# Filler products before and behind the first transposes, more of them in two later gaps, and three constant copies moved behind the first statistics

### What does this kernel compute?

```python
h = emb_table[x] + pe                                   # (4, 1024, 256)
a = layernorm(h)
h = h + attn(a)                                         # retention block
h = h + ffn(layernorm(h))                               # mixture of experts

def attn(x):
    xn = ln(x, norm1_w, norm1_b)
    q, k, v = xn @ wq + bq, xn @ wk + bk, xn @ wv + bv  # 16 heads of 16
    ret = (q @ k.T * hd ** -0.5 * Dmat) @ v             # Dmat: causal decay
    x = x + (silu(xn @ wg + bg) * group_norm(ret)) @ wo + bo
    u, g = split(ln(x, norm2_w, norm2_b) @ w_in + b_in)
    return x + silu(u) * g @ w_out + b_out

def ffn(xt):
    top_w, top_i = top_k(softmax(xt @ gate_w + gate_b), 2)
    xe = zeros((32, 308, 256)).at[top_i, place].add(xt) # place: running count, drop beyond 308
    ye = gelu(xe @ w1 + b1) @ w2 + b2
    return weighted sum of the two rows of ye of each token
```

### What was edited?

VectorE's copies of `strict`, `tokf` and `two_ones`, with the two waits around them, move from ahead of the first additions to behind the first group's statistics. TensorE gets 15 filler products ahead of the first transposes and 5 behind them; in the first step 5 in place of 2 behind the transposes of the next group; and 19 in place of 14 between the last step and the experts.

```diff
@@ dve
             dve.memset(vz[:, :, :], 0.0).then_inc(strict_set, 1)
-            dve.wait_ge(in_small, 16 * 5)
-            dve.tensor_copy(strict[:, :], const[:, K_STRICT:K_IOTA]).then_inc(strict_set, 1)
-            dve.tensor_copy(tokf[:, :], tok0).then_inc(strict_set, 1)
-            dve.tensor_tensor(two_ones[:, :], const[:, K_ID + P - 1:K_ID + P], const[:, K_ID + P - 2:K_ID + P - 1],
-                              ALU.add).then_inc(strict_set, 1)
-            dve.wait_ge(consts_set, 4)
...
             for j in range(J):
                 last = dve.bn_aggr(mv_h[:, j, :], st_h[:, j, :])
             last.then_inc(stats_h, 1)
+            dve.wait_ge(in_small, 16 * 5)
+            dve.tensor_copy(strict[:, :], const[:, K_STRICT:K_IOTA]).then_inc(strict_set, 1)
+            dve.tensor_copy(tokf[:, :], tok0).then_inc(strict_set, 1)
+            dve.tensor_tensor(two_ones[:, :], const[:, K_ID + P - 1:K_ID + P], const[:, K_ID + P - 2:K_ID + P - 1],
+                              ALU.add).then_inc(strict_set, 1)
+            dve.wait_ge(consts_set, 4)
             head_norm(0, 0)
@@ pe
                 for _ in range(n):
                     pe.matmul(bank[b][:, :], ident, const[:, 0:GT], start=True, stop=True)
 
+            keep_busy(5, 15)
             xT(0)
+            keep_busy(5, 5)
@@ pe, step
                 if ahead:
                     xT(s + 1)
                     if not second:
-                        keep_busy(5, 2)
+                        keep_busy(5, 5)
@@ pe, behind the steps
             steps(pe, step)
-            keep_busy(4, 14)
+            keep_busy(4, 19)
```

### What does the profiler show before the change?

One profiled execution on the slowest core, in us unless ns is written; L12 is line 12 of the kernel. 1 busy time (PEld: TensorE's weight loads), 2 busy tenths in 40 slices (PEclk: granted clock), 3 DMA queues, 4 the chain that ended last, 5 costly groups with the idle time before them and its releaser, 6 DMA issues.

```text
span 1037.2 us, 24230 instructions
## 1 busy us (share of the span) xinstructions
PE 975.9 (94%) x8847; PEld 873.7 (84%) x8847; DVE 833.2 (80%) x1855; ACT 564.8 (54%) x1024; POOL 526.6 (51%) x415
## 2 busy tenths in 40 slices
PE   1889999999999999998889999999999999999983
PEld 1658888888788888886749999999999999999983
DVE  4766989889888989877558888888888888988861
ACT  3435455545455465534325676667666766676641
POOL 4142638282745547443231665565556555655554
PEclk9999999999999999999989999999999999999997
DMA  8774110111111110003052655765676567656622
GB/s 264 188 165 105 35 39 33 50 55 41 62 42 52 42 37 26 18 5 108 28 164 100 183 178 169 211 181 175 172 211 180 176 172 211 174 175 178 207 63 33
DMA packets 52060, 122.04 MB, mean 118 GB/s; under 512 B 9796, under 2 KB 36222, under 8 KB 43795
## 3 DMA queue, kind: packets, MB, share of 16 engines
q1 hardware_dynamic: 32307, 101.22, 30.5%
q0 software_dynamic: 19680, 19.82, 10.0%
HBM read 90.60 MB, written 33.36 MB: 120 GB/s over the span
## 4 chain that ended last, share of the span: by engine, by line
PE 86%; DVE 5%; POOL 2%; ACT 2%; issue 2%; DMA 1%; SPq 0%; POOLq 0%; ACTq 0%; DVEq 0%
PE bank L1329 78%; PE bank L1698 2%; PE bank L1689 2%; ACT an L572 1%; DVE sm L1033 1%; POOL small L488 1%; PE bank L1337 1%; PE bank L1556 1%; PE bank L1578 1%; POOL xe L517 1%; PE bank L1667 1%; DVE a L1186 1%; PE bank L1343 1%; PE bank L1640 1%; DMA Gw<-gate_w 0%
## 5 line engine op out<-in xcount | busy, mean ns | idle before, releaser
L788 ACT ACTIVATE he<-bank,B 128x308 f32<-128x308 f32 x256 | 132.7, 518 | 175.5 <-PE bank L1329 171.0
L525 POOL TENSOR_TENSOR W2l<-W,W2h 128x1024 fp32r<-128x1024 f32 x31 | 97.8, 3155 | 180.6 <-ACT W2h L765 180.6
L1306 DVE CAST heh<-he 128x308 fp32r<-128x308 f32 x256 | 137.1, 535 | 64.1 <-ACT he L788 63.9
L539 POOL DMA_INDIRECT out<-yw,meta x96 | 158.0, 1646 | 35.2 <-issue 30.3
L1329 PE MATMUL bank<-xeh,W1h 128*128 128x308 f32 x512 | 162.8, 318 | 1.6 <-issue 1.6
L1329 PE MATMUL bank<-heh,W2h 128*128 128x308 f32 x512 | 155.7, 304 | 3.0 <-DVE yT L1289 3.0
L1329 PE MATMUL bank<-hel,W2h 128*128 128x308 f32 x512 | 155.9, 305 | 0.0
L1329 PE MATMUL bank<-xel,W1h 128*128 128x308 f32 x512 | 155.8, 304 | 0.0
L1329 PE MATMUL bank<-heh,W2l 128*128 128x308 f32 x512 | 155.5, 304 | 0.0
L1329 PE MATMUL bank<-xeh,W1l 128*128 128x308 f32 x512 | 155.1, 303 | 0.0
L1308 DVE TENSOR_TENSOR hel<-he,heh 128x308 fp32r<-128x308 f32 x256 | 122.7, 479 | 8.8
(11 more groups left out here) (245 smaller groups left out, 2341.8 us busy)
## 6 DMA issues: line engine op xcount, KB each, us to landing
W<-w SPq DMA_DIRECT2D x64, 1024.0 KB, 5.7
xe<-pl SPq DMA_DIRECT2D x1, 10062.0 KB
xr<-xe SPq DMA_DIRECT2D x32, 314.4 KB
pe_tab<-positions SPq DMA_DIRECT2D x8, 512.0 KB, 4.7
out<-hf SPq DMA_DIRECT2D x8, 512.0 KB, 3.2
out<-yw,meta POOLq DMA_INDIRECT x96, 6.7
Win<-w_in SPq DMA_DIRECT2D x1, 1364.0 KB
xe<-pl,slot POOLq DMA_INDIRECT x64
```

The lines of the kernel that those rows point to most:

```text
L525: pool.tensor_tensor(W2l[b][:, t, :], W2[:, t, :], W2h[b][:, t, :].bitcast(f32), ALU.subtract).then_inc(w2l_also, 1)
L539: pool.indirect_dma_start(out, bass.IndirectOffsetOnAxis(ap=meta[b][0:SR[j], j, 0:1].bitcast(i32), axis=0), yw[b][0:SR[j], j, :], None, co ...
L788: act.activation(he[:, m % 2, :], bank[m % 4][:, 0:C], ACT.Gelu, bias=B1_col(e, m)).then_inc(h1_taken, 1)
L1306: dve.tensor_copy(heh[b][:, m, :], he[:, m % 2, :]).then_inc(heh_set, 1)
```

### How fast was the old version?

| | |
|---|---|
| median of 3 runs | 1040.31 us (1039.16 to 1042.67) |
| profiled execution, its own time | 1039.04 us |
| its span in the trace | 1037.2 us |
| TensorE busy | 975.9 us, 94% of the span |
| VectorE busy | 833.2 us, 80% |
| ScalarE, GpSimd busy | 54%, 51% |
| chain of waits that ended last | TensorE 86%, VectorE 5% of the span |
| mean granted TensorE clock | 0.991 |

### Faster or slower?

Slower: a run takes 0.53% more time than it did.

The changed kernel took 1046.67 us (median of 8 runs, 1045.81 to 1051.31), the kernel before 1040.55 us beside it. The ratio is 1.0053 with a 95% interval of 1.0037 to 1.0069: slower by about 5.5 us. The profiled execution of the changed kernel took 1045.81 us, with a span of 1044.0 us, 6.8 us above the span before.

A forecast was written before the change was run, and what follows sets the result against it. The prediction saw a chain without slack, its transposes held behind the start fillers in TensorE's order. Start +7.5, first step +0.2 and routing gap about -1.0 us sum to +6.7 us: 1047.0 us, range 1043.6 to 1049.5.

The forecast's parts named there:

- The price of a filler: TensorE at the start: a filler call costs 0.88 us; fifteen calls, begun at half speed, take an estimated 14.7 us.
- The start of the fillers: At the start: fillers wait for the three moved copies, which end at 12.68 us or some 1.2 us earlier.
- The delay at the start: Query products start 9.2 us later and gain back about 1.6 us at full speed: +7.5 us, with no slack seen.
- The first step: In the first step: three more filler calls take 2.6 us where TensorE idles 2.40 us, so +0.2 us.
- The routing gap: Between last step and experts: five more calls (4.4 us) fill 4.23 us idle, later work runs warm: about -1.0 us.
- The sum: Whole kernel: the terms of start, first step and routing gap give +6.7 us, 1047.0 us; chance of slower 0.85.
- The way to a faster end: Whole kernel: near 1037 us if the start fillers are done when the first rows arrive; chance of faster 0.05.

### Why was the prediction right, and where its terms were off?

**The main cause.** The 15 filler products ahead of the first transposes took 14.62 us, from 12.47 to 27.09 us, in TensorE's queue ahead of transposes whose input was ready at 17.46 us; five more behind them ended at 32.26 us, where the query products' input was ready at about 31.1. With the start fillers alone taken out, the kernel took 1039.66 us, 0.9983 of the kernel before (0.9966 to 0.9999), where the whole change took 1046.67 us, 1.0053 of it. In the traces, one execution of each, the second expert's transposes start at 544.57 us without the start fillers, 552.95 with them and 546.29 in the kernel before: the start fillers cost 8.4 us, and the rest of the change gives 1.7. The move of the copies isn't the cause: with the three copies put back ahead of the additions and all fillers kept, the kernel took 1046.87 us, 1.0044 of before (1.0030 to 1.0058).

**The price of a filler: right.** The prediction read 0.88 us a call from the 14 calls of the routing gap and put 15 calls, begun at half speed, at 14.7 us; they took 14.62. One call is two instructions in the rows, and who counts one for each call has half the price. The Trainium skill (TensorE: Matmul & The Clock Gate, What's actually happening) says that an idle TensorE falls back to 1.2 GHz and goes to 2.4 GHz once it is kept busy; the trace agrees, with the first eight transposes at 1.94 us from idle and 1.04 us behind the fillers.

**The start of the fillers: 0.5 us off.** The prediction let the statistics end up to 1.2 us earlier once the copies no longer stood ahead of them. They ended 0.56 us earlier (12.12 against 12.68 us). Before, the chain at the start went through the last small constant (landed at 8.72 us); after, it goes through the gathered embedding rows, which landed at 8.36 us. Behind the wait that was taken away stood another, only 0.36 us shorter. The prediction reckoned from the landing of the last gathered rows, 10.2 us; but VectorE has four tiles to add and take statistics of, 3.3 us almost without a pause from 8.46 to 11.72 us, and so the landing of the first rows binds it. Even the 0.56 us is in part chance: with the copies put back in their old place the last constant landed at 8.37 us and the statistics ended at 12.31, so that there the move is worth 0.2 us.

**The delay at the start: right.** Forecast were 9.2 us for the query products, 1.6 us of it given back since they start at full speed, +7.5 us in all (7.6 by its own terms). By the chain the query products began at 32.26 in place of 22.86 us (+9.4), and the 60 products to the transposes of the keys (kT) took 11.22 us in place of 12.92 (-1.7). The transposes of kT came 7.70 us later. That nothing behind them has slack also held: some 500 us later, at the first expert, the delay was 7.69 us. Between the two it had reached 8.3 us, and those 0.6 us went again ahead of the first expert; where they came from isn't settled. A smaller shift did not pass whole: with the copies put back the 2.23 us that the transposes of kT came earlier than in the changed kernel had become 1.46 at the second expert.

**The first step: forecast +0.2 us, measured nothing, but only where TensorE is on time.** Five fillers in place of two were put ahead of the first step's transposes of `ret`, the output of the scores. In the changed kernel they ended at 75.79 us, with the input complete at 75.76; without the start fillers, the transposes behind them started at 67.85 us against 67.93 in the kernel before. With 4 and 3 start fillers in place of 15 and 5 the same five were not free: TensorE came to them late, and the transposes started at 70.73 us though all that they wait for was done at 68.98.

**The routing gap: right.** Forecast was -1.0 us. From the first expert's transposes to the second's the kernel before took 8.18 us (546.29 - 538.11), the changed one 7.15: -1.03. All four kernels with 19 calls in the gap took 7.09 to 7.17. The fillers end at about 545.7 us, and the rows from memory land at 545.76: the queue cost nothing here because it was sized to the wait.

**The sum.** +7.7 and -1.0 make +6.7 us at the second expert, 6.8 in the span, and 6.1 between the medians; 6.7 was forecast.

**The way to a faster end: not reached.** The prediction's other side was 1037 us, if the fillers were done when the rows arrive. With 4 fillers ahead of the transposes and 3 behind, in place of 15 and 5, that nearly held at the start (transposes at 18.25 us, full speed, kT 1.33 us earlier than before), but the kernel took 1041.75 us, 0.9991 of before (0.9976 to 1.0007). By the trace of one execution 4.1 us went in the first step: TensorE stood 2.80 us in a wait that the profile puts down to nothing, restarted at half speed, and had fillers of the first step in its queue while the work behind them was ready, some 3.1 us in all (an estimate from the start of that work and the end of its inputs). So the prediction's condition, fillers done when the first rows arrive, is not enough: the later fillers must be done in time too. Whether all this takes as much in every execution was not measured.

### What carries over to other kernels?

A filler is worth its while only as long as the work behind it isn't ready: take the price of one from a place in the trace where the same call stands, count the instructions that it makes, and size the queue by the time at which the input lands, not by the idle time before. Where its start hangs on a semaphore, moving that semaphore's work moves the filler's end too. A queue that is free because its input lands later becomes a cost as soon as the engine reaches it late, so a change upstream means sizing it again. Read each stage by itself, since a loss in the start and a gain in a gap show only as their sum in the time.

### What had not been expected

**A wait at a fixed place in TensorE's instructions, behind a packet of an instruction queue.** In the three kernels with start fillers TensorE waited for "issue" (nothing that the profile shows) in the first step: 0.96 us (until 65.49, the changed kernel), 1.72 us (until 64.03, with the three copies put back ahead of the additions) and 2.80 us (until 58.97, with 4 and 3 fillers in place of 15 and 5). In the changed kernel:

```profile
64.12 0.42 PE L1329 MATMUL bank<-sm,vz 128*32 128x128 f32 x6 [0.45 <-DVE sm L1033]
65.49 1.06 PE L1329 MATMUL bank<-sm,vz 128*32 128x128 f32 x26 [0.96 <-issue]
```

The kernel before and the one without start fillers show none there. Counted in the timelines, the wait stands behind 474 matmul instructions in all three kernels. In the third, with 26 filler instructions fewer ahead, it comes 26 further on in the work, behind the 26 products of the last row. The DMA view of the kernel with 4 and 3 fillers, 56 to 57 us, has one packet of an instruction queue (packets, MB, share):

```profile
q8 instruction: 1, 0.02, 5.5%
```

In narrower windows it moves between 56.4 and 56.6 us, in the changed kernel between 63.0 and 63.2, with the copies put back between 61.6 and 61.8: the wait ends 2.2 to 2.6 us behind the packet in all three. In the kernel before it moves between 59.6 and 59.8 us, and TensorE begins the eight transposes of which the 475th instruction is the fifth at 62.72, later than that by 2.9 us, and doesn't wait. That the wait is for this load is read from the place and the order in time, and was not tried by itself; why the packet moves when it does stays open. The Trainium skill (Runtime: NRT & Kernel Launch, Instruction fetch mechanics) says that each engine's instructions are fetched in blocks of 16 KiB over a DMA queue of its own while the block before runs, at a cost that is mostly hidden. The packet of 0.02 MB agrees; hidden the load was in the kernel before, and in these three it wasn't. In the changed kernel the chain that ended last goes past the wait, through VectorE and GpSimd; with 4 and 3 fillers and with the copies put back the wait is part of it.

**How long TensorE stayed slow.** From the first instruction after a long idle time until the pace doubled it took some 3.1 us in the changed kernel, 4.4 with 4 and 3 fillers, and 5.9 with the copies put back, by the pace of the weight loads (0.85 us apart, then 0.43). The 15 filler calls took 14.62 us with the first and 16.01 with the last, so a filler queue sized to the microsecond can be off by 1.4.

**A granted clock of 1.00 at half pace.** In the changed kernel the stretch from 12 to 15 us reads 1.00, with the fillers' instructions at half the pace of the next stretch:

```profile
12.00:15.00 3.00, 2.53 (x3) 1.18 (x4) 1.67 (x9) 0.00 (x0) 2.38 (x6) 1.00 0.99 284
15.00:20.00 5.00, 5.00 (x12) 2.24 (x11) 0.78 (x2) 2.22 (x5) 3.91 (x5) 1.00 0.97 381
```

Three matmul instructions begin in the first 3 us, twelve in the next 5. Later in a run the clock column does show the fall (0.59 from 59 to 66 us with 4 and 3 fillers, behind the wait of 2.80 us). The Trainium skill (TensorE: Matmul & The Clock Gate, Seeing it yourself) warns that the clock gate's trace events have been seen to be unreliable on trn2; these rows agree, and the spacing of equal instructions is the surer sign.
